# Message passes of a graph network: one more target stream gathered, all bands returned by plain copies, addresses read at once, zeros on another queue, first norm in halves

### What does this kernel compute?

```python
for _ in range(3):
    e = concatenate([h[src], h[dst]], axis=-1)
    e = relu(e @ Wm1 + bm1)
    e = e @ Wm2 + bm2
    m = segment_sum(e, dst, num_segments=n_nodes)
    h = relu(concatenate([h, m], axis=-1) @ Wn + bn)
x = layernorm(x + h)
x = layernorm(x + graph_transformer(x, src, dst, edge_attr_128, ...))
```

### What was edited?

For the three passes, streams 0 and 1 are picked and the targets of streams 2 and 3 are gathered (before, 0 to 2 were picked and 3 was gathered). All four streams are returned by load, addition and store (before, 0 to 2); the parts are ordered (0, 1), (3), (2), and nothing is accumulated in the passes. An engine reads the window addresses of a group by one helper call and no longer one by one. In the first pass the zeros for the attention sums are stored from ScalarE's queue and not SP's. In the first norm the residual is added in two halves, the second at the start of the next turn of the loop, a half of the rows has its own semaphore, and ScalarE takes the root of the next block ahead of the last two rows of this one.

```diff
-PARTS = ((0, 1), (2,), (3,))
-PART_AT = (0, 3, 5)
+PARTS = ((0, 1), (3,), (2,))
+PART_AT = (0, 3, 6)
...
-PASS_PLAN = Plan(picked=(0, 1, 2), returned_parts=(0, 1))
+PASS_PLAN = Plan(picked=(0, 1), returned_parts=(0, 1, 2))
...
-def load_base(g, eng, i, b, j):
-
-    return eng.value_load(g.bases[0:1, bass.ds((i + b * g.PAIRS) * TILES + j, 1)], min_val=0, max_val=g.N - WINDOW)
+def load_bases(g, eng, i, b, streams):
+
+    first, n = streams[0], len(streams)
+    assert tuple(streams) == tuple(range(first, first + n))
+    _, bases = g.nc.values_load_multi_w_load_instructions(
+        g.bases[0:1, bass.ds((i + b * g.PAIRS) * TILES + first, n)], [eng.engine], min_val=0, max_val=g.N - WINDOW)
+    return dict(zip(streams, bases))
...
-    bases = {j: load_base(g, sp, i, b, j) for j in plan.returned}
+    bases = load_bases(g, sp, i, b, plan.returned)
...
+    bases = load_bases(g, sp, i, b, plan.picked)
     for j in plan.picked:
-        base = load_base(g, sp, i, b, j)
-        sp.dma_start(windows[b][:, chunks_of(b, j), :].rearrange("p c f -> p (c f)"), window_of(table, base, b, j)
+        sp.dma_start(windows[b][:, chunks_of(b, j), :].rearrange("p c f -> p (c f)"), window_of(table, bases[j], b, j)
                      ).then_inc(s["windows_loaded"][b], 16)
...
                     load_windows(g, s, sp, runs, i, b, table, windows, plan)
-                    zero(i, b)
...
                     if not first:
                         copy_window_sums(*ahead(i, b, -1))
+                    zero(act, i, b)
...
-            def add_residual(n, i, b, last, kept):
-                dve.wait_ge(s["sums_loaded"][b], i * 16 + 16)
...
-                dve.wait_ge(s["normed"][b], i)
-                dve.scalar_tensor_tensor(out=total[b][:, :], in0=sums_in[b][:, :], scalar=0.0,
-                                         in1=block_of(g, kept, n, x_in[b]),
-                                         op0=ALU.max, op1=ALU.add).then_inc(s["residual_added"][b], 1)
+            def add_residual(n, i, b, last, kept, h):
+                if h == 0:
+                    dve.wait_ge(s["sums_loaded"][b], i * 16 + 16)
...
+                dve.wait_ge(s["half_normed" if h == 0 else "normed"][b], i)
+                cols = slice(h * HALF, (h + 1) * HALF)
+                return dve.scalar_tensor_tensor(out=total[b][:, cols], in0=sums_in[b][:, cols], scalar=0.0,
+                                                in1=block_of(g, kept, n, x_in[b])[:, cols],
+                                                op0=ALU.max, op1=ALU.add)
...
-            def body(n, i, b, then):
+            def body(n, i, b, last, kept, then):
+                add_residual(n, i, b, last, kept, 1).then_inc(s["residual_added"][b], 1)
                 measure_rows(n, i, b)
                 if then:
-                    add_residual(*then)
+                    add_residual(*then, 0)
                 find_shifts(n, b)
...
+                norm_rows(0, ROWS // 2).then_inc(s["half_normed"][b], 1)
+                norm_rows(ROWS // 2, ROWS - 2)
+                if not last:
+                    find_root(n + 1)
+                norm_rows(ROWS - 2, ROWS).then_inc(s["normed"][b], 1)
```

More of the change, by code:

```diff
@@ L85, in returned @@
     def returned(self):
-        return tuple(j for u in self.returned_parts for j in PARTS[u])
+        return tuple(sorted(j for u in self.returned_parts for j in PARTS[u]))
     @property
@@ L834, in add_group @@
             return
-        bases = {j: load_base(g, pool, i, b, j) for j in plan.accumulated}
+        bases = load_bases(g, pool, i, b, plan.accumulated)
         pool.wait_ge(s["result_ready"][b], i + runs + 1)
@@ L1031, in _, with zero @@
                     window_result_of, PAIRS, plan))
+        def zero(eng, i, b):
+            if zeros is not None:
+                eng.dma_start(rows_of(g.attn_sums, i * 2 * GROUP + b * GROUP, GROUP, TILES),
+                              zeros).then_inc(s["zeros_stored"], 16)
         @block.sync
         def _(sp):
[L1035 to L1039, removed]
             def general(sp):
@@ L1044, in general @@
                         load_offsets(g, s, sp, runs, i, b, g.offset_table, offsets, "same_ready")
-                        zero(i, b)
+                        zero(sp, i, b)
             def windowed(sp):
@@ L1217, in copy_window_sums @@
                 n = (i + runs) * 2 + b
-                bases = {j: load_base(g, act, i, b, j) for j in plan.returned}
+                bases = load_bases(g, act, i, b, plan.returned)
                 if plan.accumulated:
@@ L1442, in _ @@
         def _(dve):
-            def add_residual(n, i, b, last, kept):
-                dve.wait_ge(s["sums_loaded"][b], i * 16 + 16)
-                if not kept:
-                    dve.wait_ge(s["x_loaded"][b], (i - g.EARLY // 2) * 16 + 16 * (len(pieces) if last else 1))
-                dve.wait_ge(s["normed"][b], i)
-                dve.scalar_tensor_tensor(out=total[b][:, :], in0=sums_in[b][:, :], scalar=0.0,
-                                         in1=block_of(g, kept, n, x_in[b]),
-                                         op0=ALU.max, op1=ALU.add).then_inc(s["residual_added"][b], 1)
+            def add_residual(n, i, b, last, kept, h):
+                if h == 0:
+                    dve.wait_ge(s["sums_loaded"][b], i * 16 + 16)
+                    if not kept:
+                        dve.wait_ge(s["x_loaded"][b], (i - g.EARLY // 2) * 16 + 16 * (len(pieces) if last else 1))
+                dve.wait_ge(s["half_normed" if h == 0 else "normed"][b], i)
[3 more added lines that the diff above has]
+                                                op0=ALU.max, op1=ALU.add)
             def measure_rows(n, i, b):
@@ L1465, in find_shifts @@
                                          op1=ALU.mult).then_inc(s["shifts_ready"], 1)
-            def body(n, i, b, then):
+            def body(n, i, b, last, kept, then):
+                add_residual(n, i, b, last, kept, 1).then_inc(s["residual_added"][b], 1)
                 measure_rows(n, i, b)
                 if then:
-                    add_residual(*then)
+                    add_residual(*then, 0)
                 find_shifts(n, b)
-            add_residual(0, 0, 0, False, KEPT)
-            for first, end, kept in ((0, g.EARLY // 2 - 1, KEPT), (g.EARLY // 2 - 1, g.EARLY // 2, NOT_KEPT),
-                                     (g.EARLY // 2, g.BLOCKS // 2 - 1, NOT_KEPT)):
+            add_residual(0, 0, 0, False, KEPT, 0)
+            for first, end, kept, following in ((0, g.EARLY // 2 - 1, KEPT, KEPT),
+                                                (g.EARLY // 2 - 1, g.EARLY // 2, KEPT, NOT_KEPT),
+                                                (g.EARLY // 2, g.BLOCKS // 2 - 1, NOT_KEPT, NOT_KEPT)):
                 for i in loop(dve, first, end):
[L1477 to L1481, removed]
+                    body(i * 2, i, 0, False, kept, (i * 2 + 1, i, 1, False, kept))
+                    body(i * 2 + 1, i, 1, False, kept, (i * 2 + 2, i + 1, 0, False, following))
+            n, i = g.BLOCKS - 1, g.BLOCKS // 2
+            body(n - 2, i - 1, 0, False, NOT_KEPT, (n - 1, i - 1, 1, False, NOT_KEPT))
+            body(n - 1, i - 1, 1, False, NOT_KEPT, (n, i, 0, True, NOT_KEPT))
+            body(n, i, 0, True, NOT_KEPT, None)
         @block.scalar
@@ L1486, in body, with norm_rows @@
                 x1_rows = block_of(g, kept, n, x1[b])
[L1487 to L1491, removed]
+                def norm_rows(first, end):
+                    for r in range(first, end):
+                        row = slice(r * D, (r + 1) * D)
+                        last_row = act.activation(x1_rows[:, row], total[b][:, row], ACT.Identity,
+                                                  bias=minus_mean[b][:, r, :], scale=inverse[b][:, r, :])
+                    return last_row
                 act.wait_ge(s["shifts_ready"], n + 1)
@@ L1495, in body, with find_root @@
                     act.wait_ge(s["x1_stored"][b], i * 16)
[L1496 to L1500, removed]
+                norm_rows(0, ROWS // 2).then_inc(s["half_normed"][b], 1)
[3 more added lines that the diff above has]
+                norm_rows(ROWS - 2, ROWS).then_inc(s["normed"][b], 1)
+            def find_root(n):
+                act.wait_ge(s["row_moments"], n + 1)
+                act.activation(root[:, :, :], row_moments[:, :, 1:2], ACT.Sqrt,
+                               bias=g.eps_col[:, 0:1]).then_inc(s["rooted"], 1)
+            find_root(0)
             over_early_blocks(g, act, body)
@@ L2408, in gnn_then_transformer @@
         clear()
-        finish_messages(g, sems("f", "sums_loaded x_loaded x1_stored residual_added normed",
+        finish_messages(g, sems("f", "sums_loaded x_loaded x1_stored residual_added half_normed normed",
                                 "row_stats row_moments rooted inverted shifts_ready"))
```

### What did one profiled run look like?

The page is one execution under the profiler, slowest core; times in us unless marked ns, Lnnn a source line. Parts: engine busy times, 40 slices in busy tenths (PEclk is TensorE's granted clock), DMA queues, the critical chain, the costliest instruction groups (busy, mean ns, idle before and its releaser), DMA issues. The chain is left out here.

```text
span 5120.9 us, 120584 instructions
## 1 busy us (share of the span) xinstructions
PE 4314.7 (84%) x27168; PEld 3409.4 (67%) x27168; DVE 2968.2 (58%) x7996; ACT 1599.6 (31%) x3348; POOL 2697.2 (53%) x2995
## 2 busy tenths in 40 slices
PE   7799999988899999888999997009999997679953
PEld 6677777768677777686777775008888887544433
DVE  3355555543455555434555555767777775866587
ACT  2222222213122222232222222654444443333366
POOL 1366666631666666415666664117888887000034
PEclk9999999999999999999999998559999999989955
DMA  7777777779677777696777776678999998640357
GB/s 260 235 199 200 200 198 201 199 191 314 168 182 182 180 179 182 172 314 178 183 181 183 180 182 163 213 265 179 188 186 189 186 186 156 208 148 0 104 204 278
DMA packets 817014, 985.03 MB, mean 192 GB/s; under 512 B 112487, under 2 KB 692134, under 8 KB 816934
## 3 DMA queue, kind: packets, MB, share of 16 engines
q1 hardware_dynamic: 488582, 520.95, 34.1%
q0 software_dynamic: 197968, 375.28, 33.7%
q10 hardware_dynamic: 130384, 87.88, 5.4%
HBM read 615.49 MB, written 368.18 MB: 192 GB/s over the span
## 5 line engine op out<-in xcount | busy, mean ns | idle before, releaser
L768 POOL DMA_INDIRECT gathered_m<-sums,numbers_m x980 | 952.9, 972 | 313.7 <-issue 312.5
L1201 ACT ACTIVATE hidden_m<-ps_hidden_m,bm_col 128x512 f32<-128x512 f32 x294 | 202.0, 687 | 1350.5 <-PE ps_hidden_m L1085 1350.5
L1095 PE MATMUL ps_msg_m<-Wm2n_sb,hidden_m 128*128 128x128 f32 x4704 | 580.1, 276 | 45.2 <-issue 44.3
L1095 PEld LDWEIGHTS ps_msg_m<-Wm2n_sb,hidden_m 128*128 128x128 f32 x4704 | 548.3, 192 | 59.4 <-issue 59.0
L768 POOL DMA_INDIRECT gathered_m<-in_x_dram,numbers_m x490 | 479.3, 978 | 162.9 <-issue 162.0
L1081 PE MATMUL ps_hidden_m<-turned_m,Wm_sb 128*128 128x512 f32 x1176 | 556.0, 595 | 0.0
L1085 PE MATMUL ps_hidden_m<-turned_m,Wm_sb 128*128 128x512 f32 x1176 | 552.6, 592 | 0.0
L1157 PE MATMUL ps_sum_m<-messages_m,spread_m 128*128 128x128 f32 x4410 | 540.8, 275 | 2.3 <-DVE messages_m L1284 2.3
L1157 PEld LDWEIGHTS ps_sum_m<-messages_m,spread_m 128*128 128x128 f32 x4410 | 515.8, 192 | 4.4 <-DVE messages_m L1284 2.9
L1284 DVE TENSOR_TENSOR messages_m<-ps_msg_m,bm2n_all 128x512 f32<-128x512 f32 x294 | 203.4, 692 | 538.0 <-PE ps_msg_m L1095 538.0
L842 POOL DMA_DIRECT2D sums<-window_sums_m x294 | 292.9, 996 | 420.4 <-ACT window_sums_m L1224 373.2
(11 more groups left out here) (191 smaller groups left out, 7566.1 us busy)
## 6 DMA issues: line engine op xcount, KB each, us to landing
bands_m<-sums SPq DMA_DIRECT2D x441, 128.0 KB
sums<-window_sums_m POOLq DMA_DIRECT2D x294, 192.0 KB
sums<-window_sums_m ACTq DMA_DIRECT2D x441, 128.0 KB
sums_in_u<-sums SPq DMA_DIRECT2D x98, 512.0 KB, 4.4
sums<-new_sums_u POOLq DMA_DIRECT2D x98, 512.0 KB, 4.6
near_offsets_m<-near_table SPq DMA_DIRECT2D x294, 128.0 KB
windows_m<-sums SPq DMA_DIRECT2D x294, 128.0 KB
bands_m<-sums SPq DMA_DIRECT2D x441, 64.0 KB
```

Of the source, the lines that this page charges most:

```text
L768: pool.indirect_dma_start(out=into, out_offset=None, in_=table, in_offset=bass.IndirectOffsetOnAxis(ap=index, axis=0)).then_inc(s["gathere ...
L1095: mm = pe.matmul(ps_msg[:, j * D:(j + 1) * D], hidden[m][:, j * P:(j + 1) * P], g.Wm2n_sb[:, m, :], start=(m == 0), stop=(m == 1))
L1201: act.activation(hidden[0][:, :], ps_hidden[0][:, :], ACT.Relu, bias=g.bm1_col[:, 0:1]).then_inc(s["hidden_ready"][0], 1)
```

### What were the times without the change?

| | |
|---|---|
| time, median of 3 runs | 5119.58 us (5114.56 to 5128.23) |
| the profiled execution's own time | 5122.5 us |
| its span | 5120.9 us |
| granted TensorE clock, mean | 0.933 |
| TensorE busy | 4314.7 us (84%) |
| VectorE busy | 2968.2 us (58%) |
| GpSimd busy | 2697.2 us (53%) |
| ScalarE busy | 1599.6 us (31%) |
| DMA moved | 985.03 MB, 192 GB/s |

### What was expected?

The prediction took TensorE to set the pace of the message passes. Its gains, 97 + 35 + 15 = 147 us, less some for dearer transfers, made about 140 us, or 4980 us, range 4925 to 5055.

### Faster or slower?

New time over old: 0.9648, so faster.

The kernel after takes 4941.2 us (median of 4 runs, 4932.91 to 4952.55), and the kernel before, on the same chip, 5121.1 us. The ratio is 0.9648, with a 95% interval of 0.963 to 0.9666: about 180 us are gone. The profiled execution has a span of 4950.7 us against 5120.9 us, which is 170.2 us less.

The account below looks back on a forecast made before the run.

Parts of the forecast that it names:

- TensorE's work: Message passes: four pick matmuls fewer and one transpose more per group, about 0.33 us; 97 us over 294 groups.
- The price of 0.11 us per matmul: Stream 2's pick on TensorE: eight matmuls from 1713.43 to the next layer at 1714.33, 0.11 us each.
- Pass one: Reading addresses at once and moving zeros to ScalarE brings pass one to the others' pace; 35 us counted.
- The cap: Most that pass one could gain by reaching the pace of the other passes: 49 us.
- SP's instructions: Pass one: SP looks full, with six address reads per group of about 0.57 us each, and stores the zeros.
- GpSimd: Passes: loses the accumulating store, gains a sixth gather; 7.8 us per group, just under TensorE's new 8.2 us.
- The way in which I feared that it would end slower: Gathers of 1.1 us instead of 0.97 make GpSimd the pace at 8.9 us per group; near 5190 us; slower 0.06.
- Dearer transfers: Bands now read and written by plain copies: takes some off the 147 us sum, leaving about 140 us.
- First norm: ScalarE waits 81.8 us for the shifts; early root and residual in halves return 15 us.

### Why was the prediction right?

The forecast of 4980 us, in a range of 4925 to 5055 us, held the measured 4941.2 us. The main cause is as forecast: in the message passes TensorE works without a gap, and four product matmuls per group of 512 edges were replaced by one transpose. The whole change with the targets of the third stream picked by TensorE again took 5033.9 us, against 4937.89 us for a kernel that differs from the change only in where the zeros are stored: 96 us, in a step of 8.45 us per group that falls to 8.11 us. That gain needed two other engines relieved with it: with each address read by its own instruction again the kernel took 5128.11 us, and with the accumulating store of one stream put back 5119.34 us, against 5121.1 us for the kernel before.

The forecast was 39 us too high. Its sum of 140 us stands against 180 us measured: the passes gave 161.5 us where 125 us were forecast, and most of what is missing lies in pass one, below. That the time still fell inside the range, 16 us above its lower end, is owed to the width of the range and not to that term.

**TensorE's work, forecast 97 us.** Measured 96 us by the medians, of which the traces place 87.8 us in the passes, evenly (28.5 to 29.9 us each). The price of 0.11 us per matmul, read from the start of the picks and the start of the next layer, and not from the 0.276 us that the profile gives as the duration of one, was right: the matmuls overlap. One reading was not: the forecast said that TensorE leaves no gap in the passes, but in pass one of the kernel before it was idle for 36 of 700 us. It leaves none in the kernel after.

**Pass one, forecast 35 us of at most 49.** This is the term that was too small. With the picks put back, but the rest of the change in place, pass one still took 848.1 us against 912.6 us before: 64.5 us. The cap was too low on two counts. The distance between the passes, which I took from counts of matmul records over a stretch (9.1 less 8.6 us per group), is 912.6 - 854.5 = 58.1 us between the starts of the stages; and pass two was not at TensorE's pace itself, for with the picks put back it took 847.7 us in place of 854.5 us.

**What held pass one.** The forecast named SP's instructions, and that stands: with each address read by its own instruction again, and everything else of the change in place, the kernel took 5128.11 us, no better than before, SP had no wait left in the passes, and VectorE waited 157.2 of 500 us for the offsets that SP loads. But the forecast gave the credit to the reads and to moving the zeros together, and for the zeros it was wrong. That move alone took 5116.39 us, nothing gained, and undoing it in the finished kernel gave 4937.89 us, nothing lost. It does not follow that the zeros are free for SP. On the kernel before, moving them took about 0.55 us of issues off SP in each group of pass one, and its register reads of addresses grew from 2.08 to 2.58 us. In the finished kernel, putting them back on SP cut its waits from 70.7 to 8.5 of 500 us; there was just room for them. The Trainium skill, "Trainium Kernel Development and Optimization", section Key Constraints, says that DMAs issued from SP, ACT and POOL run on the same 16 DMA engines, and that issuing from several engines saves only the sequencer's issue time. The two runs agree in that nothing beyond issue time was gained, and they show that even the issue time saved was worth nothing here, before as after; that the transfers share the DMA engines they do not show.

**Reading addresses at once, alone, was not enough either.** On the kernel before it took 5084.35 us, 29.3 us off pass one, where SP still waited for nothing. There it reads three addresses twice per group, and a read of three takes 1.1 us at the median in pass one (0.67 us in pass two) where one address takes 0.27 us, so the reads themselves took 2.20 us per group, no less than the 2.08 us of six single reads. With all four streams returned SP reads four addresses in one instruction, and pass one reached TensorE's pace: 848.1 us with three windows and the zeros moved, 817.6 us with two windows and the zeros on SP. Which of these differences from the 883.3 us of the reads alone was needed is not separated by these runs.

**GpSimd, forecast to stay just under TensorE.** It does: it waits about 1.1 us for the row numbers to gather by, ahead of every second group. With the accumulating store back in place the same six gathers gave 5119.34 us and a step of 8.67 us on GpSimd. The gain of 96 us on TensorE could be had only because GpSimd lost the accumulating issue, 1.04 us per group, in the same change. The way in which I feared that it would end slower, gathers of 1.1 us, did not come, and it was added up wrongly: six times 1.1 plus 0.32 us is 8.5 us per group and not 8.9 us. The gathers kept their pace: they took 0.957 us, with the DMA engines busy for 0.81 of pass one.

**Dearer transfers, forecast about 7 us.** They cost nothing that can be seen; the passes have no gap on TensorE.

**First norm, forecast 15 us.** Measured 17.7 us. The wait for the shifts, of which 76.4 us were ScalarE's and not the 81.8 us that the forecast put down to it, went to 0.6 us, but the loop is now closed by VectorE's half addition, statistics and moments (ScalarE waits 37.7 us for these) and by the stores of the blocks that are not kept (21.8 us).

### What carries over to other kernels?

When several engines run within a few per cent of each other, add up the instructions of each one per step, address reads and issue gaps included, and relieve all of them in one change: here SP (8.77 to 9.09 us per group with single reads) or GpSimd (8.67 us with the accumulating store), left as it was, took back the whole gain of 180 us, and TensorE (8.45 us with the picks put back) 96 us of it. An engine that waits for nothing in the profile may be the one that sets the pace, even if its issue lines cover only a part of the time. Measure such a change by undoing one part at a time, since single parts made alone may show nothing.

### What was not expected of the hardware?

The time to read addresses into an engine's registers did not simply grow with their number. One instruction TENSOR_LOAD of SP read one address in 0.27 us at the median, two in 0.48 us and three in 0.67 us, but four in 0.31 us in the kernel after (0.55 us with stream 2 picked again, pass two). Its records between 1400 and 1900 us (ns, least, median, longest; first and last start in us) are, for SP reading one (zeros moved, else as before), SP reading three and ScalarE reading three (addresses at once, else as before), and ScalarE reading four (the kernel after):

```profile
L826 SPq TENSOR_LOAD <-bases x356: 262/271/614, 1400.0 to 1900.0; - x178
...
L828 SPq TENSOR_LOAD <-bases x118: 665/670/769, 1401.7 to 1897.0; - x118
...
L828 ACTq TENSOR_LOAD <-bases x60: 695/705/714, 1400.5 to 1899.2; - x60
...
L828 ACTq TENSOR_LOAD <-bases x62: 305/309/322, 1401.0 to 1896.0; - x62
```

So returning the fourth stream, done for GpSimd's sake, also made SP's read ahead of the bands shorter, 0.67 us for three with the accumulating store put back and 0.31 us for four without it. With the register operations around them, single reads between window loads cost 0.65 us each ((2.66 - 1.37) / 2).

The gap ahead of the first window tells less: with three addresses read at once it is 1.84 us and with two 1.39 us, but with one it is 0.95 us in pass two of the kernel before and 1.38 us with single reads in the kernel after. Single reads are sometimes much longer than their median, up to 1.7 us. On the kernel before they were longer in pass one with the zeros on ScalarE's queue (three windows with their reads took 3.01 us, against 2.68 us with SP storing the zeros); in the kernel after, with combined reads, they were longer with the zeros on SP (1.23 against 0.79 us per group). So the queue that stores the zeros does not by itself explain it, and what slows the reads was not found out.
